# Cross-attention maxima: two heads of a pair reduced by one VectorE instruction from two neighbouring PSUM banks

### Which function is being tuned?

```python
q = x @ Wq.T + bq                       # x: 8 x 512 x 256
k = context @ Wk.T + bk                 # context: 8 x 1601 x 256
v = context @ Wv.T + bv
...                                     # split into H = 16 heads of d = 16
scores = jnp.einsum('bhtd,bhcd->bhtc', q, k) / jnp.sqrt(jnp.asarray(d, x.dtype))
attn = jax.nn.softmax(scores, axis=-1)
out = jnp.einsum('bhtc,bhcd->bhtd', attn, v)
...
return out @ Wo.T + bo
```

### What was edited?

Where two consecutive items of the stream are the maxima of the two heads of a pair for the same block, they are given two neighbouring work banks (0 and 1, or 2 and 3), of those two pairs of banks the one whose younger item is the older. VectorE waits for both and reduces both by one instruction over 128 x 2 x 512 elements, which raises the semaphore by 2. In mixed chunks the order of the items is another, so there nothing is paired, and tails aren't either. The order of TensorE's work is unchanged.

```diff
+def is_pair(n):
+
+    one, two = STREAM[n:n + 2] if n + 1 < len(STREAM) else (STREAM[n], STREAM[n])
+    return one[0] == two[0] == "max" and one[1:3] + one[4:] == two[1:3] + two[4:] and (one[3], two[3]) == (0, 1)
+
+
+PAIRED = [is_pair(n) for n in range(len(STREAM))]
...
+    def age(k):
+        return (last[k] is not None, last[k] or 0, k)
+
     for n in fills:
-        o = min(range(W_BANKS), key=lambda k: (last[k] is not None, last[k] or 0, k))
-        bank[n], before[n], last[o] = o, last[o], n
+        if PAIRED[n]:
+            o = min(range(0, W_BANKS, 2), key=lambda k: max(age(k), age(k + 1)))
+            bank[n], before[n], last[o] = o, last[o], n
+        elif n and PAIRED[n - 1]:
+            o = bank[n - 1] + 1
+            bank[n], before[n], last[o] = o, last[o], n
+        else:
+            o = min(range(W_BANKS), key=age)
+            bank[n], before[n], last[o] = o, last[o], n
     return bank, before
...
-                dve.wait_ge(filled, n + 1)
-                if kind == "max":
+                if n and PAIRED[n - 1]:
+                    return
+                dve.wait_ge(filled, n + 2 if PAIRED[n] else n + 1)
+                if PAIRED[n]:
+                    _, _, pair, _, t, i = item
+                    nc.vector.tensor_reduce(out=mx[:, 2 * pair:2 * pair + 2, t, i], in_=ps[:, WORK + BANK[n]:WORK + BANK[n] + 2, :],
+                                            axis=AX.X, op=ALU.max).then_inc(drained_v, 2)
+                elif kind == "max":
```

### What does the profiler show before the change?

The page is one execution under the profiler, slowest core; times in us unless marked ns, Lnnn a source line. Parts: engine busy times, 40 slices in busy tenths (PEclk is TensorE's granted clock), DMA queues, the critical chain, the costliest instruction groups (busy, mean ns, idle before and its releaser), DMA issues. The chain is left out here.

```text
span 1855.3 us, 38620 instructions
## 1 busy us (share of the span) xinstructions
PE 1750.4 (94%) x13810; PEld 1052.0 (57%) x13810; DVE 1434.4 (77%) x2979; ACT 1189.1 (64%) x2495; POOL 553.0 (30%) x654
## 2 busy tenths in 40 slices
PE   7999967899999999999999999999999998789999
PEld 5787755356446545645654663564565332457875
DVE  5888876888888898898888889888888893484355
ACT  4343331578778877877877877788788777425531
POOL 2111100522244133142314305323331000256675
PEclk9999975799999999999999999999999998799999
DMA  6000019107315331730722453083063200345564
GB/s 206 2 2 2 2 60 177 39 12 167 77 20 121 82 72 64 138 72 2 156 59 59 100 102 72 38 158 76 4 130 79 31 1 1 119 129 158 172 193 130
DMA packets 67435, 152.28 MB, mean 82 GB/s; under 512 B 12384, under 2 KB 39008, under 8 KB 67104
## 3 DMA queue, kind: packets, MB, share of 16 engines
q1 hardware_dynamic: 60432, 131.20, 30.5%
q0 software_dynamic: 6816, 18.62, 3.7%
HBM read 95.82 MB, written 53.23 MB: 80 GB/s over the span
## 5 line engine op out<-in xcount | busy, mean ns | idle before, releaser
L1492 DVE TENSOR_REDUCE x_mx<-x_ps 128x1 f32<-128x512 f32 x1536 | 957.9, 682 | 155.2 <-PE x_ps L1103 111.9
L1387 ACT ACTIVATE x_probs<-x_ps 128x512 f32<-128x512 f32 (+1 forms) x1664 | 873.7, 600 | 279.6 <-PE x_ps L1247 279.4
L1247 PE MATMUL x_ps<-x_qst,x_kst 50*128 50x512 f32 (+1 forms) x1664 | 619.5, 444 | 23.2 <-ACT x_probs L1387 22.7
L1229 PE MATMUL x_ps<-x_probs,x_vst 128*17 128x512 f32 (+1 forms) x3328 | 444.5, 607 | 6.6 <-ACT x_ou L1364 4.8
L1247 PEld LDWEIGHTS x_ps<-x_qst,x_kst 50*128 50x128 f32 (+1 forms) x1664 | 275.7, 182 | 112.0 <-ACT x_probs L1387 98.4
L1103 PE MATMUL x_ps<-x_kst,x_qst 48*128 48x512 f32 x826 | 317.0, 416 | 1.6
L1181 PE MATMUL x_ps<-x_kst,x_qst 48*128 48x512 f32 x710 | 270.7, 476 | 15.6 <-DMA x_qst<-q_parts 8.9
L1181 PEld LDWEIGHTS x_ps<-x_kst,x_qst 48*128 48x128 f32 x710 | 118.4, 195 | 180.0 <-DVE x_mx L1492 131.3
L1103 PEld LDWEIGHTS x_ps<-x_kst,x_qst 48*128 48x128 f32 x826 | 153.8, 186 | 11.4 <-DVE x_mx L1492 10.4
L1421 POOL TENSOR_TENSOR x_vst<-x_kp,x_bv 128x320 f32<-128x320 f32 x32 | 27.9, 872 | 389.4 <-ACT x_kp L1338 361.0
L969 POOL TENSOR_TENSOR x_kp<-x_rest,x_zero 128x256 fp32r<-128x256 f32 (+1 forms) x98 | 55.7, 568 | 197.4 <-ACT x_rest L1358 154.7
(11 more groups left out here) (254 smaller groups left out, 2858.7 us busy)
## 6 DMA issues: line engine op xcount, KB each, us to landing
x_kst<-k_parts SPq DMA_DIRECT2D x192, 200.1 KB, 9.2
k_parts<-x_kp SPq DMA_DIRECT2D x16, 1601.0 KB, 5.5
x_kp<-in_ctxT SPq DMA_DIRECT2D x8, 1601.0 KB, 7.9
x_qst<-q_parts SPq DMA_DIRECT2D x192, 64.0 KB, 6.1
sorted_y<-f_yt SPq DMA_DIRECT2D x26, 384.0 KB
q_parts<-x_qp SPq DMA_DIRECT2D x8, 1024.0 KB, 4.3
x_all<-in_x SPq DMA_DIRECT2D x8, 512.0 KB, 3.8
rows_x<-f_xn SPq DMA_DIRECT2D x8, 512.0 KB, 8.0
```

The lines of the kernel that those rows point to most:

```text
L1229: m = pe.matmul(ps[32 * j:32 * j + HD + 1, PV, :], vst[g][0:w, q, j, :], probs[0:w, slot, :], start=q == 0, stop=q == SC - 1)
L1247: pe.matmul(ps[0:w, n % S_BANKS, :], kst[g][rows, pair, c * P:c * P + w], qst[g][rows, pair, :], start=True, stop=True).then_inc(s_filled, 1)
L1387: nc.scalar.activation(probs[0:w, s % (2 * GH), :], ps[0:w, s % S_BANKS, :], ACT.Exp, scale=HD ** -0.5).then_inc(exp_done, 1)
L1492: nc.vector.tensor_reduce(out=mx[:, 2 * pair + half, t, i:i + 1], in_=o, axis=AX.X, op=ALU.max).then_inc(drained_v, 1)
```

### What were the times without the change?

| | |
|---|---|
| median of 3 runs | 1856.99 us (1845.86 to 1869.15) |
| the profiled execution | 1857.13 us, span 1855.3 us |
| TensorE (PE) busy | 1750.4 us, 94% |
| VectorE (DVE) busy | 1434.4 us, 77% |
| ScalarE (ACT) busy | 1189.1 us, 64% |
| GpSimd (POOL) busy | 553.0 us, 30% |
| granted TensorE clock, mean | 0.966 |
| VectorE maxima, line 1492 | 1536 instructions, 957.9 us busy |

### Did it help?

Run time went up by 3.8%.

| | before | changed |
|---|---|---|
| median | 1853.99 us (1845.86 to 1869.15, 4 runs) | 1931.51 us (1927.73 to 1937.1, 4 runs) |
| ratio to before | | 1.0385, 95% interval 1.0342 to 1.0428 |
| the profiled execution | 1857.13 us, span 1855.3 us | 1927.73 us, span 1925.6 us |
| VectorE (DVE) busy | 1434.4 us | 1419.6 us |
| VectorE on maxima | 957.9 us, 1536 instructions | 941.6 us, 1181 instructions |

What follows compares the result with a forecast made beforehand. VectorE was taken to set the pace in chunks without a woven piece, and in-order TensorE to pass on every stall. Stalls of +41 us less a 14 us gain made +27 us: 1884 us, range 1850 to 1912.

Steps and rivals of the forecast that it cites:

- In the chunks without a woven piece VectorE sets the pace: Chunks without a woven piece: four maxima each, about 0.61 us apiece in a run, were taken to bound the chunk.
- Duration of the wide reduction: VectorE's reduction over 1024 columns: about 1.15 us, some 0.1 us less than two over 512 columns.
- Clean chunks gain 0.2 us each: About 70 chunks with two pairs and no piece: each about 0.2 us shorter, 14 us in all.
- A second pair behind a piece is given the banks of the first and waits for its reduction: About 58 chunks with a piece between pairs: TensorE stalls on average 0.7 us, 41 us in all.
- Behind wo: Chunks with the longer piece wo between their pairs: little stall was expected of the second pair.
- The strongest case for the other side: Whole kernel: stalls hidden, VectorE saves 355 times 0.1 us, about 1822 us; faster by over 2% given 0.06.
- with no slack: Chunks with a piece between pairs: all 41 us of stalls count, as TensorE runs in order and the next chunk follows directly.
- the term of +41: Stalls of the second pair in about 58 chunks with a piece, on average 0.7 us: 41 us added.
- the term of -14: Gain of about 0.2 us in each of about 70 clean chunks: 14 us saved.

### Why was the prediction right or wrong?

Main cause. The kernel got slower (1.0385 of before, 1.0342 to 1.0428) because in 65 steps of the attention loop ("chunks") a small extra job ("piece"; they are called shift, oT, xnT and wo) stands between two pairs of maxima and takes a work bank too. The choice of neighbouring banks then gives the second pair the very two banks that VectorE is still reducing for the first. The second pair's first matmul stands at the head of TensorE's order and waits for the whole reduction of 1024 columns: 1.08 us of idle TensorE in a chunk with a shift, which goes from 2.69 to 3.80 us. Over the trace these 65 chunks cost 59.7 of the 71.9 us that the attention loop became longer. With the pairing undone only in chunks with a piece the kernel took 1.0012 of before (0.9978 to 1.0047), and those chunks 2.69 to 2.91 us again.

Banks and width each do harm. With the new banks but single reductions such a chunk took 3.29 us (kernel 1.0232 of before), with the wide reduction but banks by age for the second pair 3.56 us (kernel 1.0276). With scores and values taken ahead of the second pair the chunk with the shift took 2.63 us, but a mixed chunk (a projection woven in, nothing paired) behind it 4.04 instead of 2.95 us, and the kernel 1.0501 of before: the wait had moved, not gone.

The points of the prediction (1884 us, range 1850 to 1912, measured 1931.51):

- "In the chunks without a woven piece VectorE sets the pace", above all in the clean ones, which carry two pairs and no piece: wrong, and the first step that failed. It was read from four reductions of about 0.61 us in a chunk and from the 131 us that the weight loads of their matmuls sat idle for VectorE. But a weight load's idle time isn't idle time of the array: the matmuls of those weights stood idle 15.6 us in all, the most of it for a DMA. A clean chunk with four maxima took 2.63 us before, a chunk with none 2.60 us; it is bound by a loop that VectorE has no part in: with three PSUM banks for four scores, the fourth score waits until the first has been turned into an exponential, and the values come behind it. With half of each exponential left out, so each 0.215 us shorter, the chunk fell by 0.21 us, with single and with wide reductions alike.
- Duration of the wide reduction, about 1.15 us: measured 1.223 us, against 0.682 us for one of 512 columns, so 541 ns for 512 more columns. VectorE was spared 957.9 - 941.6 = 16.3 us, 0.05 us for each of 355 pairs instead of 0.1: in a run a reduction starts before the one ahead of it has ended (six took 3.67 us), so two cost less than twice 0.682 us. The Trainium skill, "VectorE: DVE Perf Modes", section "The TRN2 errata — SBUF-src ops pay a fixed extra latency per instruction", gives 120 + columns cycles at 0.96 GHz from PSUM where no perf mode applies; by it an estimate is 658 ns and 1192 ns, and the trace lies 3 to 4% above.
- Clean chunks gain 0.2 us each, 14 us in all: wrong, they gained 0.00 us (2.63 us before and after), because what was shortened wasn't what they wait for.
- A second pair behind a piece is given the banks of the first and waits for its reduction: right, in the mechanism and in the 58 chunks with shift, oT and xnT. The size was too small: 0.7 us was said on average, and (32.4 + 12.4 + 12.7) / 58 = 0.99 us was measured. A shift cost 1.08 us (said 0.9), oT and xnT 0.9 us (said 0.6). The pair was taken to be full 0.35 us after the start of its second matmul; in fact the reduction starts 0.54 us after that start, and then lasts 1.23 and not 1.15 us. Behind wo little was said, and 0.3 us a chunk was measured.
- Left out: the chunks with tails and norm, +5.0 us in 30 chunks at full clock (3.14 instead of 3.03 us, as with the new banks and single reductions; 3.04 us with their pairs undone), and the chunks of the first batch with six maxima, about +1.2 us. Left out too was the granted clock: by where it fell in these two executions it adds about 6 us. Whether the change has a part in that was not settled.
- The strongest case for the other side, stalls hidden behind exponentials and values and the whole saving counted (1822 us): neither half came true. TensorE stood idle, and the saving shortened nothing.
- The stalls were said to lie on the path "with no slack": right for the loss. Nothing of it was won back in later chunks; the mixed chunks took 2.96 us before and after.

So the term of +41 should have been about +60, and the term of -14 should have been 0. With norm (5.0), six maxima (1.2) and the clock (6.0) that makes the 72 us between the two traces. The direction of the sum was right, and so was the mechanism of the stall; the time fell outside the range because of its size and of a gain that wasn't there.

### What carries over to other kernels?

Merging two instructions over two buffers turns n buffers into n/2 units. Before that, follow who holds which buffer in every kind of step, above all where a third user comes between two pairs: a "least recently used" rule over pairs can choose the busiest pair. And ask whether the engine that is relieved is the one waited for: look for the same step elsewhere in the trace with that engine's work absent (here a chunk without maxima, 2.60 against 2.63 us), rather than go by its busy share or by idle times of weight loads.

Where an in-order engine is blocked on a buffer, putting other work ahead helps only if the buffer's next use isn't moved into the next step's way.

### What did the runs show of the hardware?

- From the start of a 512-column matmul to the start of the VectorE reduction or the exponential that waits for it, it took 0.54 to 0.57 us, and from the end of the reduction to the matmul that waits for its bank 0.05 us. The hand-over from TensorE is what makes a refill of the same bank dear: 0.54 + 1.23 + 0.05 us.
- The granted clock of TensorE fell to 0.50 (1.2 GHz) for stretches of very different length, at different places in different kernels: 33 us beginning within the last group in the kernel before, 13 us in the first batch and about 7 us in three chunks with norm of the last batch of the changed one, several batches and the whole last group with the banks alone. Such a chunk took 4.0 to 5.6 us instead of 2.6 to 3.8. Why it fell there was not settled. The windows view of the run with the new banks and single reductions, in the first chunks of a middle batch, and below it the same place of the next batch at the full clock:

```profile
841.00:844.00 3.00, 3.00 (x18) 2.28 (x18) 1.36 (x4) 1.09 (x2) 0.00 (x0) 0.50 0.96 386
844.00:847.00 3.00, 3.00 (x16) 0.80 (x14) 1.38 (x3) 1.08 (x2) 0.28 (x1) 0.50 1.10 292
...
1007.20:1010.20 3.00, 3.00 (x22) 1.31 (x20) 2.79 (x7) 2.00 (x5) 0.00 (x0) 1.00 0.96 378
```

TensorE counts as fully busy in all three (3.00 of 3.00 us), with 18 and 16 matmuls at half the clock and 22 at the full one: a full busy share at half the clock is no sign of more work.
